# Cross attention's opening in another order, and a wait per pair of folds

## The chip, the cores and the metric

One core of a Trainium2 chip runs the whole program. The metric is the device time of one execution, in microseconds (us); the median of three executions stands for the kernel. TensorE is PE, VectorE DVE, ScalarE ACT, GpSimd POOL, and SyncE (SP) issues the transfers.

## The reference

A transformer block on x (64 batches x 64 rows x 256) with a context of 64 x 256 x 256: cross attention, self attention and a mixture of experts, each added to x. The change touches cross attention alone:

```python
def _L0_xattn_ref(query, key, value, Wq, bq, Wk, bk, Wv, bv, Wo, bo, ln_gamma, ln_beta):
    ...
    q = (query @ Wq + bq).reshape(b, sq, N_HEAD, KEY_DIM)
    k = (key @ Wk + bk).reshape(b, key.shape[1], N_HEAD, KEY_DIM)
    v = (value @ Wv + bv).reshape(b, value.shape[1], N_HEAD, VALUE_DIM)
    scores = jnp.einsum('bhqd,bkhd->bhqk', q, k) / TEMP
    attn = jax.nn.softmax(scores, axis=-1)
    out = jnp.einsum('bhqk,bkhd->bqhd', attn, v).reshape(b, sq, N_HEAD * VALUE_DIM)
    out = out @ Wo + bo + residual
```

Here query is the layer-normalised x, key and value are the context, and there are 16 heads of 64.

## The kernel before, in words

`cross_attention` works on 16 groups of 4 batches (256 rows of x). It never computes k: each head's q is multiplied by that head's rows of Wk ("fold", `do_fold`, giving `qk`), and the scores are `qk` against the transposed context. float32 values are split into a high and a low part (`_hi` written by ACT out of PSUM, `_lo` the rest by DVE), and `exact3` multiplies high by high, high by low and low by high. Every PSUM bank so passes PE, then ACT, then DVE, and is free for PE again when DVE has signalled `freed`. The banks of `ring` (four) are handed out in the order that `ring_order` lists.

A group has eight steps: steps 0 to 3 are heads 0 to 7 of the four batches, steps 4 to 7 heads 8 to 15. A step computes four pairs of heads' scores (`do_scores`), their peaks on DVE (`peaks`), the exponentials on ACT (`exps`), the normalising on DVE, the transposes of the probabilities (`do_pT`, for the step before) and their product with the context (`do_pc`, two steps back). The q of the other half comes at steps 2 and 6 and its folds at steps 3 and 7, so that the scores of steps 0 and 4 follow upon folds. `peaks` needs `qbk`, the part of the scores that the key bias gives (x against `wqb`, the products of Wq and bk summed over each head).

Each engine has a program written out by hand: a part ahead of the groups (setup), then group -1 (`kind == -1`, which prepares group 0), group 0, a loop over groups 1 to 14, group 15 and a tail. An engine takes its instructions in that order, so what waits holds up everything behind it.

The opening before: SP loads all of Wk and Wq (1 MB each), the small vectors (bq twice and bv one element at a time, bo, gamma, beta), bk and bq spread over the partitions, x, the context, Wv and Wo. PE waits for both weights, transposes Wk (L760, 16 transposes, two heads each) and waits until ACT (L397, L404) and DVE (L505, L514) have split all of Wq and Wk, in 16 quarter-sized pieces for Wk. DVE then waits for all eight small loads, Wv and Wo among them (before L608), normalises x (rstd is POOL's, L368; L626), splits the context (L521) and x, and sums the products with bk (L554, L556), all ahead of q's low halves (L537). PE goes through the context's transposes (L802), x's (L878), q (L771), the folds (L815), `qbk` and the scores (L771).

Two places decide what waits for what:

```python
                pe.wait_ge(weights_in, 32)
                ...
                pe.wait_ge(setup_hi, 17)
                pe.wait_ge(setup_lo, 17)
...
                    if b == 0:

                        for h in range(HALF - RING, HALF):
                            if half == 0:
                                wait_freed(pe, g, ("fold", 1, h), -1)
                            else:
                                wait_freed(pe, g, ("fold", 0, h))
```

Of the kernel before, what the change touches and what calls it, by code (L numbers as in the profile page):

```python
# [21 lines left out]
P = 128  # L22
# [20 lines left out]
LINKS_PER_GROUP = 47  # L43

# [53 lines left out]
def ring_order(kind):  # L98
# [35 lines left out]
def cross_attention(nc, t, x1_dram):  # L134
    with ExitStack() as ctx:
# [53 lines left out]
        wstage = pc[:, :, :, :].rearrange("p c h n -> p (c h n)")  # L189
        biases = oT[:, :, :].rearrange("p h n -> p (h n)").rearrange("p (i n) -> p i n", i=2)  # L190
# [5 lines left out]
        weights_in = sem("weights_in")  # L196
        small_in = sem("small_in")
        biases_in = sem("biases_in")
        wqb_done = sem("wqb_done")
        pool_setup = sem("pool_setup")  # L200
# [30 lines left out]
        SPLIT = ("ctxT", "xT", "fold", "pt")  # L231
# [49 lines left out]
        with nc.Block() as block:  # L281
            @block.sync
            def _(sp):
# [10 lines left out]
                sp.dma_start(wstage[:, 0:2048].rearrange("p (c n) -> p c n", c=DC),  # L294
                             t["L0_xattn_Wk"].rearrange("(c p) n -> p c n", p=P)).then_inc(weights_in, 16)
                sp.dma_start(wstage[:, 2048:4096].rearrange("p (c n) -> p c n", c=DC),
                             t["L0_xattn_Wq"].rearrange("(c p) n -> p c n", p=P)).then_inc(weights_in, 16)
                sp.dma_start(bq_low[:, :], t["L0_xattn_bq"].rearrange("(h d) -> d h", d=DK),
                             allow_slow_non_contiguous=True).then_inc(small_in, 16)
                sp.dma_start(bq[:, :], t["L0_xattn_bq"].rearrange("(m p) -> p m", p=P),  # L300
                             allow_slow_non_contiguous=True).then_inc(small_in, 16)
                sp.dma_start(bv[:, :], t["L0_xattn_bv"].rearrange("(m p) -> p m", p=P),
                             allow_slow_non_contiguous=True).then_inc(small_in, 16)
                for tile, name in ((bo, "bo"), (gamma, "ln_gamma"), (beta, "ln_beta")):
                    sp.dma_start(tile[:, :], t[f"L0_xattn_{name}"].partition_broadcast(P)).then_inc(small_in, 16)

                sp.sem_inc(x1_stored, 16)
                for i, name in enumerate(("bk", "bq")):
                    sp.dma_start(biases[:, i], t[f"L0_xattn_{name}"].partition_broadcast(P)).then_inc(biases_in, 16)
                for g in turns(sp):  # L310
                    if g.kind == -1:
                        sp.dma_start(x_in[:, :, :], x_ap(x_tiles, 0)).then_inc(x_loaded, 16)
                        for b in range(GB):
                            load_ctx(g, b)
                        sp.dma_start(wv[:, :, :], t["L0_xattn_Wv"].rearrange("(c p) n -> p c n", p=P)).then_inc(small_in, 16)
                        sp.dma_start(wo[:, :, :], t["L0_xattn_Wo"].rearrange("(m p) n -> p m n", p=P)).then_inc(small_in, 16)
                        continue
# [18 lines left out]
            def _(pool):  # L336
# [33 lines left out]

                for g in turns(pool):
                    if g.kind == -1:
                        rsqrt(g, 0, ln_stats, ln_rstd, 1)
                        for b in range(GB):
                            split_ctx(g, b)
                        continue
# [17 lines left out]
            def _(act):  # L394

                act.wait_ge(weights_in, 32)
                nc.scalar.activation(wq_hi[:, :, :], wstage[:, 2048:4096].rearrange("p (c n) -> p c n", c=DC),  # L397
                                     ACT.Identity).then_inc(setup_hi, 1)
                for j in range(4):
                    act.wait_ge(setup_T, j + 1)  # L400
                    for hp in range(2):
                        src = ring[DK * hp:DK * hp + DK, j, :].rearrange("p (m n) -> p m n", m=2)
                        for low in range(2):
                            nc.scalar.activation(wk_hi[DK * low:DK * low + DK, 4 * j + hp:4 * j + hp + 3:2, :],  # L404
                                                 src, ACT.Identity).then_inc(setup_hi, 1)
# [4 lines left out]
                def ctx_upper(g, b):  # L410
                    bank, _ = wait_filled(act, g, ("ctxT", b))
                    upper(g, None, ctxT_hi[:, b], bank.rearrange("p (c n) -> p c n", c=DC))

# [35 lines left out]
                for g in turns(act):  # L449
                    if g.kind == -1:  # L450
                        for b in range(GB):
                            ctx_upper(g, b)
                        xT_upper(g)
                        for m in range(2):
                            q_upper(g, 1, m)
                        for h in range(HALF):
                            fold_upper(g, 1, h)
                        continue
                    for s in range(STEPS):
# [16 lines left out]
                        if g.cur:  # L476
                            exps(g, s)
                        if b == 2 and (g.next if half else g.cur):
# [14 lines left out]
            def _(dve):  # L493
# [9 lines left out]
                dve.wait_ge(weights_in, 32)  # L503
                dve.wait_ge(setup_hi, 1)
# [1757 lines left out]
```

## Time and profile before

| what | value |
|---|---|
| median of three executions | 2363.28 us (2362.44 to 2363.5) |
| the profiled execution's own time | 2361.46 us |
| its span, first to last instruction | 2359.7 us |
| PE, DVE, ACT, POOL busy | 91%, 67%, 55%, 29% of the span |
| TensorE's granted clock, mean | 0.975 of full speed |
| one group of cross attention in the loop | 89.9 us from one load of x (299.91 us) to the next (389.83 us) |

The table's busy shares are means over stages with different limits. A stage is read by itself: which engine is busy in it without a gap, and, where none is, which wait ended last before each idle engine went on. The profiled execution lies 1.8 us below the median.

### The profile page before, as it was taken

Reading aid. Unit: us, or ns where it says so; the run is one execution under the profiler, and the core shown is the slowest. Engines: PE = TensorE matmul, PEld = TensorE weight load, DVE = VectorE, ACT = ScalarE, POOL = GpSimd, SP = SyncE. Lnnn points to the kernel's source line nnn. Section 1 sums busy time; section 2 is a strip of 40 time slices with the busy share of each in tenths; the row PEclk is TensorE's granted clock in tenths of the full one; section 3 lists DMA queues with packets and bytes.
Section 4 is the critical chain, followed back from the end, with each engine's and each line's share of the span. In section 5 each row is a group of like instructions: output and inputs, shape, how many; then the busy total and the mean of one; then the engine's idle time right before and its main releaser. Section 6 shows DMA issues by size and latency. Waiting matters only on the chain. (4 is left out here: it accounts for less than half of the span.)

```text
span 2359.7 us, 48915 instructions
## 1 busy us (share of the span) xinstructions
PE 2142.0 (91%) x16724; PEld 1864.1 (79%) x16725; DVE 1592.0 (67%) x3520; ACT 1288.2 (55%) x3078; POOL 689.1 (29%) x657
## 2 busy tenths in 40 slices
PE   4899999999999999999999999489997996999997
PEld 4788888888888888888888887367775785888886
DVE  6667668667667667677677675278885755666665
ACT  4655555556556556566565564156665443555554
POOL 1001011011010010010010010167775075777765
PEclk9999999999999999999999999699998998999999
DMA  4000010010010010010010000252224231333332
GB/s 141 5 23 23 9 31 22 9 31 18 13 31 18 13 31 18 13 31 18 13 31 13 18 9 10 59 203 78 78 78 156 76 97 40 52 54 55 54 53 43
DMA packets 102670, 104.39 MB, mean 44 GB/s; under 512 B 14032, under 2 KB 92624, under 8 KB 102608
## 3 DMA queue, kind: packets, MB, share of 16 engines
q1 hardware_dynamic: 86736, 84.62, 11.5%
q0 software_dynamic: 15872, 18.95, 5.0%
q8 instruction: 38, 0.62, 0.1%
q14 instruction: 24, 0.20, 0.0%
HBM read 72.73 MB, written 30.81 MB: 44 GB/s over the span
## 5 line engine op out<-in xcount | busy, mean ns | idle before, releaser
L441 ACT ACTIVATE probs<-scores,nbias 128x256 f32<-128x256 f32 x512 | 236.0, 475 | 181.1 <-DVE nbias L579 179.4
L771 PE MATMUL scores<-ctxT_hi,qk_hi 128*128 128x256 f32 x1024 | 300.1, 293 | 11.8 <-DVE qk_lo L521 10.7
L771 PE MATMUL scores<-ctxT_hi,qk_lo 128*128 128x256 f32 x1024 | 289.6, 283 | 0.0
L771 PE MATMUL scores<-ctxT_lo,qk_hi 128*128 128x256 f32 x1024 | 288.3, 282 | 0.0
L521 DVE TENSOR_TENSOR pT_lo<-ring,pT_hi 128x512 fp32r<-128x512 f32 x256 | 166.4, 687 | 164.3 <-ACT pT_hi L408 163.4
L368 POOL TENSOR_TENSOR rstd<-mv,power 128x2 f32<-128x2 f32 x32 | 22.2, 694 | 723.9 <-DVE mv L621 723.9
L408 ACT ACTIVATE qk_hi<-ring 128x512 fp32r<-128x512 f32 x256 | 139.5, 613 | 154.3 <-PE ring L815 151.5
L771 PE MATMUL ring<-pT_hi,ctx_hi 128*128 128x512 f32 x512 | 207.0, 404 | 10.5 <-DVE ctxT_lo L521 6.1
L521 DVE TENSOR_TENSOR qk_lo<-ring,qk_hi 128x512 fp32r<-128x512 f32 x256 | 159.1, 683 | 78.5 <-ACT qk_hi L408 78.4
L771 PEld LDWEIGHTS scores<-ctxT_hi,qk_hi 128*128 128x128 f32 x1024 | 193.8, 189 | 15.6 <-issue 14.0
L771 PE MATMUL ring<-pT_hi,ctx_lo 128*128 128x512 f32 x512 | 201.9, 394 | 0.0
L771 PE MATMUL ring<-pT_lo,ctx_hi 128*128 128x512 f32 x512 | 200.5, 392 | 0.0
L771 PEld LDWEIGHTS scores<-ctxT_lo,qk_hi 128*128 128x128 f32 x1024 | 194.5, 190 | 0.0
L771 PEld LDWEIGHTS scores<-ctxT_hi,qk_lo 128*128 128x128 f32 x1024 | 192.4, 188 | 0.0
L842 PE MATMUL ring<-ident,probs 128*128 128x128 f32 x1024 | 144.6, 279 | 47.8 <-DVE q_st L537 44.8
L537 DVE SCALAR_TENSOR_TENSOR q_st<-ring,bq_low,q_st 64x256 fp32r<-64x256 f32 x256 | 123.3, 482 | 91.2 <-ACT q_st L425 87.3
L842 PEld LDWEIGHTS ring<-ident,probs 128*128 128x128 f32 x1024 | 114.5, 141 | 80.1 <-DVE q_st L537 54.3
L408 ACT ACTIVATE pT_hi<-ring 128x512 fp32r<-128x512 f32 x256 | 145.3, 616 | 57.0 <-PE ring L842 57.0
L570 DVE TENSOR_REDUCE peak<-scores 128x2 f32<-128x512 f32 x256 | 165.9, 685 | 6.1 <-PE scores L771 6.1
L602 DVE TENSOR_SCALAR probs<-probs,rinv 128x256 f32<-128x256 f32 x512 | 146.3, 350 | 4.5
L447 ACT ACTIVATE pc<-ring 128x512 f32<-128x512 f32 x256 | 140.8, 608 | 9.0 <-PE ring L771 8.3
L815 PE MATMUL ring<-q_st,wk_hi 128*128 128x256 f32 x512 | 137.9, 304 | 6.6 <-DVE qk_lo L521 3.7
(259 smaller groups left out, 5956.6 us busy)
## 6 DMA issues: line engine op xcount, KB each, us to landing
ctx_raw<-in_ctx_dram SPq DMA_DIRECT2D x64, 256.0 KB, 2.7
experts_w<-in_L_ffn_We_dram SPq DMA_DIRECT2D x24, 512.0 KB, 8.2
x_in<-in_x_dram SPq DMA_DIRECT2D x16, 256.0 KB, 2.8
x_again<-in_x_dram SPq DMA_DIRECT2D x16, 256.0 KB, 2.9
x_stream<-z SPq DMA_DIRECT2D x16, 256.0 KB, 2.2
s_x<-x_stream SPq DMA_DIRECT2D x32, 128.0 KB, 2.0
s_x_again<-x_stream SPq DMA_DIRECT2D x32, 128.0 KB, 2.0
x_normalised<-s_xl SPq DMA_DIRECT2D x32, 128.0 KB, 1.7
```

Of the source, the lines that this page charges most:

```text
L368: nc.gpsimd.tensor_tensor(rstd[:, which, :], mv[:, which, :, 1], power[:, :], ALU.pow).then_inc(done, 1)
L408: nc.scalar.activation(out, bank, ACT.Identity).then_inc(hi_done, 1)
L441: nc.scalar.activation(probs[:, s % 2, p, :], scores[:, s % 2, p // 2, (p % 2) * SK:(p % 2 + 1) * SK], ACT.Exp, bias=nbias[:, s % 2, p:p + ...
L447: nc.scalar.activation(out, rows(bank), ACT.Identity).then_inc(free, 1)
L521: nc.vector.tensor_tensor(out, rows(ring[:, k, :]), hi, ALU.subtract).then_inc(freed[k], 1)
L537: last = nc.vector.scalar_tensor_tensor(out=q_st[DK:P, h, :], in0=ring[DK * hp:DK * hp + DK, k, i * GT:(i + 1) * GT], scalar=bq_low[:, tar ...
L570: last = nc.vector.tensor_reduce(peak[:, s % 2, 2 * j:2 * j + 2], scores[:, s % 2, j, :].rearrange("p (i k) -> p i k", i=2), AX_X, ALU.max)
L602: last = nc.vector.tensor_scalar(probs[:, s % 2, p, :], probs[:, s % 2, p, :], rinv[:, s % 2, p:p + 1], None, ALU.mult)
L771: last = nc.tensor.matmul(out, a, b, start=(n == 0), stop=(n == 3 * len(pairs) - 1))
L815: last = nc.tensor.matmul(bank[:, c * GT:(c + 1) * GT], w[:, target * HALF + h, c * P:(c + 1) * P], q_st[:, h, :], start=(n == 0), stop=(n ...
L842: last = nc.tensor.transpose(bank[:, p * P:(p + 1) * P], probs[:, (s - 1) % 2, p, k * P:(k + 1) * P], ident[:, :])
```

## The change

It has seven parts.

1. **Loads** go out in another order: x, half of Wk (heads 0 to 7), half of Wq, bq, bk, the other half of Wq, context 0, bq spread over the partitions, contexts 1 to 3, the other half of Wk, then bv, bo, gamma, beta, Wv and Wo. Each has its own semaphore or waits where it is used.
2. **Wk's transposes** become 64 columns wide (`wk_heads`), 64 instructions where there were 16, and fill whole heads, so that one instruction each of ACT and DVE splits two heads. Heads 0 to 7 are done in group -1, through the four banks of `scores`; heads 8 to 15 in steps 0 and 1 of group 0, through `ring`.
3. **Wq** is split in two halves, the second in steps 0 and 1 of group 0.
4. **The order of group -1**: x, q, the rest of the first half of Wk, context 0, the folds, contexts 1 to 3.
5. **The key-bias sums** leave DVE. POOL does them (`weights_by_bk`): a product of 1024 columns and six additions of halves, three times over, each instruction waiting for the one before.
6. **`qbk` of group 0** moves behind the scores of step 0; DVE waits there for POOL (`wqb_done`).
7. **The waits ahead of the scores** of steps 0 and 4, in every group: each pair of heads waits for its own two folds.

```diff
@@ ring_order
     if kind == -1:
-        out += [("ctxT", b) for b in range(GB)]
         out.append(("xT",))
         out += [("q", 1, m) for m in range(2)]
+        out.append(("ctxT", 0))
         out += [("fold", 1, h) for h in range(HALF)]
-        out.append(("qbk",))
+        out += [("ctxT", b) for b in range(1, GB)]
         return out
...
+        if kind == 0 and s == 0:
+            out.append(("qbk0",))
+        if kind == 0 and s < 2:
+            out += [("wk", 2 * s), ("wk", 2 * s + 1)]
@@ POOL
+                def weights_by_bk(c):
+
+                    src = wq_raw[:, c, :] if c < DC else biases[:, 1]
+                    nc.gpsimd.tensor_tensor(products[:, 0], src, biases[:, 0], ALU.mult).then_inc(wqb_step, 1)
+                    pool.wait_ge(wqb_step, WQB_STEPS * c + 1 + (c == DC))
+                    n = DK // 2
+                    parts = products[:, 0].rearrange("p (h d) -> p h d", d=DK)
+                    for i in range(WQB_STEPS - 1):
+                        out = parts[:, :, 0:n] if n > 1 else wqb[:, c, :].unsqueeze(2)
+                        nc.gpsimd.tensor_tensor(out, parts[:, :, 0:n], parts[:, :, n:2 * n], ALU.add).then_inc(wqb_step, 1)
+                        pool.wait_ge(wqb_step, WQB_STEPS * c + i + 2 + (c == DC))
+                        n //= 2
...
                     if g.kind == -1:
                         rsqrt(g, 0, ln_stats, ln_rstd, 1)
+                        pool.wait_ge(wq_in[0], 16)
+                        pool.wait_ge(wq_in[1], 16)
+                        pool.wait_ge(bk_in, 16)
+                        for c in range(DC):
+                            weights_by_bk(c)
...
+                        pool.wait_ge(bq_wide_in, 16)
+                        weights_by_bk(DC)
@@ ACT, group 0
+                        if g.kind == 0 and s < 2:
+                            for i in range(2 * s, 2 * s + 2):
+                                wk_upper(g, i)
+                        if g.kind == 0 and s == 0:
+                            wq_upper(1)
@@ DVE, group 0
+                        if s == 0 and g.kind == 0:
+
+                            dve.wait_ge(wqb_done, 2)
+                            keep_qbk(g, ("qbk0",))
+                            wait_freed(dve, g, ("qbk0",))
+                            dve.wait_ge(small_in, 16 * 6)
...
+                        if g.kind == 0 and s < 2:
+                            for i in range(2 * s, 2 * s + 2):
+                                wk_lower(g, i)
+                        if g.kind == 0 and s == 1:
+                            wq_lower(1)
@@ PE
+                def wk_heads(bank, h):
+
+                    for e in range(2):
+                        for c in range(DC):
+                            for low in range(2):
+                                last = nc.tensor.matmul(
+                                    bank[low * DK:(low + 1) * DK, (e * DC + c) * P:(e * DC + c + 1) * P],
+                                    wk_raw[:, c, (h + e) * DK:(h + e + 1) * DK], ident[:, :], start=True, stop=True)
+                    return last
...
                     for p in range(PAIRS):
+                        if b == 0:
+
+                            for h in (2 * p, 2 * p + 1):
+                                if half == 0:
+                                    wait_freed(pe, g, ("fold", 1, h), -1)
+                                else:
+                                    wait_freed(pe, g, ("fold", 0, h))
...
                     if g.kind == -1:
-                        for b in range(GB):
+                        do_xT(g)
+                        pe.wait_ge(wq_lo_done, 1)
+                        do_q(g, 1)
+                        for j in range(2, 4):
+                            wk_heads(scores[:, j // 2, j % 2, :], 2 * j).then_inc(setup_T, 1)
+                        do_ctxT(g, 0)
+                        pe.wait_ge(setup_lo, 4)
+                        do_fold(g, 1, range(HALF))
+                        for b in range(1, GB):
                             do_ctxT(g, b)
-                        do_xT(g)
-                        do_q(g, 1)
-                        do_fold(g, 1, range(HALF))
-                        pe.wait_ge(wqb_done, 1)
-                        do_qbk(g)
                         continue
...
+                        if g.kind == 0 and s == 0:
+                            pe.wait_ge(wqb_done, 1)
+                            do_qbk(g, ("qbk0",))
+                        if g.kind == 0 and s < 2:
+                            for i in range(2 * s, 2 * s + 2):
+                                do_wkT(g, i)
```

DVE's order from the start to group 0's first peaks, before. L514 is Wk's low half, L608 to L626 the layer norm, L554 and L556 the key-bias sums, L537 q's low half:

```order
L505 TENSOR_TENSOR wq_lo<-pc,wq_hi 128x2048 [waits setup_hi,weights_in]
L514 TENSOR_TENSOR wk_lo<-ring,wk_hi 64x2x256 [waits setup_hi]
...
L608 BN_STATS stats<-x_in 128x6 [waits x_loaded,small_in]
...
L521 TENSOR_TENSOR ctxT_lo<-ring,ctxT_hi 128x512 [waits hi_done] x4
L521 TENSOR_TENSOR xT_lo<-ring,xT_hi 128x512 [waits hi_done]
L554 TENSOR_TENSOR probs<-pc,oT 128x1024 [waits biases_in]
L556 TENSOR_REDUCE wqb<-probs 128x16 [waits wqb_step]
...
L537 SCALAR_TENSOR_TENSOR q_st<-ring,bq_low,q_st 64x256 [waits hi_done]
```

The same stretch of DVE now:

```order
L651 BN_STATS stats<-x_in 128x6 [waits x_loaded]
...
L569 TENSOR_TENSOR wq_lo<-pc,wq_hi 128x2x512 [waits wq_hi_done]
L575 TENSOR_TENSOR xT_lo<-ring,xT_hi 128x512 [waits hi_done]
L697 TENSOR_TENSOR wk_lo<-scores,wk_hi 128x512 [waits setup_hi] x2
L595 SCALAR_TENSOR_TENSOR q_st<-ring,bq_low,q_st 64x256 [waits hi_done,bq_in]
...
L697 TENSOR_TENSOR wk_lo<-scores,wk_hi 128x512 [waits setup_hi] x2
L575 TENSOR_TENSOR ctxT_lo<-ring,ctxT_hi 128x512 [waits hi_done]
L575 TENSOR_TENSOR qk_lo<-ring,qk_hi 128x8x64 [waits hi_done] x8
L575 TENSOR_TENSOR ctxT_lo<-ring,ctxT_hi 128x512 [waits hi_done] x3
L632 SCALAR_TENSOR_TENSOR qbk<-ring,wqb 64x2x8 [waits filled3,wqb_done]
```

The layer norm stands first and waits for x alone; 16 quarter pieces of Wk's low half became 4 whole ones here; the sums are gone, and `qbk` waits for POOL instead.

PE in the loop, behind the transposes of the probabilities at the end of step 3, where the scores of step 4 start, before:

```order
L842 MATMUL ring<-ident,probs 128x128 [waits freed3]
L842 MATMUL ring<-ident,probs 128x128 x3
L257 REGISTER_ALU
L788 REGISTER_ALU [waits freed1,freed0]
L771 MATMUL scores<-ctxT_hi,qk_hi 128x256 [waits exp_done]
```

And now, up to the fourth pair's first matmul:

```order
L905 MATMUL ring<-ident,probs 128x128 [waits freed3]
L905 MATMUL ring<-ident,probs 128x128 x3
L844 REGISTER_ALU
L834 MATMUL scores<-ctxT_hi,qk_hi 128x256 [waits exp_done]
...
L269 REGISTER_ALU
L834 MATMUL scores<-ctxT_hi,qk_hi 128x256 [waits freed1,freed0]
```

`freed1` and `freed0` are the banks of the last two folds. Their wait moved from ahead of the first pair to ahead of the fourth, behind 18 matmuls.

## Rows read from the trace of the kernel before

**Rows 1.** Windows, core 0: busy PE, PEld, DVE, ACT, POOL; granted clock, DMA share, GB/s.

```profile
0.00:50.00 50.00, 20.83 (x104) 19.02 (x105) 34.42 (x52) 23.77 (x40) 9.83 (x16) 0.97 0.53 165
...
210.00:1380.00 1170.00, 1117.24 (x7705) 978.69 (x7705) 812.28 (x2019) 676.61 (x1781) 116.41 (x130) 1.00 0.07 21
```

**Rows 2.** Timeline of the opening: start us, us, engine, line, operation [idle before <-releaser].

```profile
8.53 1.91 ACT L397 ACTIVATE wq_hi<-pc 128x2048 fp32r<-128x2048 f32 x1 [6.43 <-DMA pc<-in_L_xattn_Wq_dram]
...
8.55 3.68 PE L760 MATMUL ring<-ident,pc 128*128 128x128 f32 x16 [8.55 <-DMA pc<-in_L_xattn_Wq_dram]
...
10.55 2.29 DVE L505 TENSOR_TENSOR wq_lo<-pc,wq_hi 128x2048 fp32r<-128x2048 f32 x1 [10.41 <-ACT wq_hi L397]
...
12.81 11.49 DVE L514 TENSOR_TENSOR wk_lo<-ring,wk_hi 64x512 fp32r<-64x512 f32 x16
...
26.92 0.75 DVE L608 BATCH_NORM_STATS2 stats<-x_in 128x6 f32<-128x256 f32 x2 [2.62 <-DMA wo<-in_L_xattn_Wo_dram]
...
29.20 2.02 DVE L626 TENSOR_SCALAR xln<-x_in,mv,rstd 128x256 f32<-128x256 f32 x2 [0.93 <-POOL rstd L368]
...
32.09 1.08 PE L878 MATMUL ring<-ident,xln 128*128 128x128 f32 x4 [4.05 <-DVE ctxT_lo L521]
...
33.22 0.60 ACT L408 ACTIVATE xT_hi<-ring 128x512 fp32r<-128x512 f32 x1 [4.54 <-PE ring L878]
...
34.59 0.58 PE L771 MATMUL ring<-xT_hi,wq_hi 128*128 128x256 f32 x1 [1.41 <-DVE xT_lo L521]
...
40.12 1.92 ACT L425 ACTIVATE q_st<-ring,bq 64x256 fp32r<-64x256 f32 x4 [0.64 <-PE ring L771]
...
40.66 3.98 DVE L537 SCALAR_TENSOR_TENSOR q_st<-ring,bq_low,q_st 64x256 fp32r<-64x256 f32 x8
...
42.69 0.39 PE L815 MATMUL ring<-q_st,wk_hi 128*128 128x256 f32 x1 [2.61 <-DVE q_st L537]
...
48.42 0.17 PE L771 MATMUL ring<-wqb_hi,xT_hi 128*128 128x16 f32 x1
...
50.33 0.36 PE L771 MATMUL scores<-ctxT_hi,qk_hi 128*128 128x256 f32 x1 [0.51 <-DVE qk_lo L521]
```

**Rows 3.** TensorE's waits, 0 to 1450 us: total us, times, longest.

```profile
PE scores L771 <- DVE qk_lo L521: 10.7, 15, 0.7
...
PE scores L771 <- issue: 1.2, 2, 0.6
```

**Rows 4.** Timeline of one later group: last six qk_lo, the scores behind them.

```profile
353.93 3.68 DVE L521 TENSOR_TENSOR qk_lo<-ring,qk_hi 128x512 fp32r<-128x512 f32 x6 [2.62 <-ACT qk_hi L408]
...
357.85 0.38 PE L771 MATMUL scores<-ctxT_hi,qk_hi 128*128 128x256 f32 x1 [0.73 <-DVE qk_lo L521]
...
360.83 0.60 PE L802 MATMUL ring<-ident,ctx_raw 128*128 128x128 f32 x4
```

**Rows 5.** Transfers of the first 60 us: KB each, us from issue to landing.

```profile
pc<-in_L_xattn_Wk_dram SPq DMA_DIRECT2D x1, 1024.0 KB, 4.8
```

**Rows 6.** Timeline of SyncE's queue in the opening.

```profile
0.82 0.45 SPq L294 DMA_DIRECT2D pc<-in_L_xattn_Wk_dram  x1
...
2.60 2.22 SPq L300 DMA_DIRECT2D bq<-in_L_xattn_bq_dram  x1
```

**Rows 7.** Timeline of TensorE: the value projection, 64 columns wide.

```profile
326.93 3.67 PE L857 MATMUL ring<-pc,wv 128*64 128x256 f32 x32
```

**Rows 8.** Timeline of group 0: constants kept, third step's exponentials.

```profile
52.81 0.75 DVE L589 SCALAR_TENSOR_TENSOR qbk<-ring,wqb 64x16 f32<-64x16 f32 x4
...
66.89 0.47 ACT L441 ACTIVATE probs<-scores,nbias 128x256 f32<-128x256 f32 x1 [3.72 <-DVE nbias L579]
```

**Rows 9.** GpSimd, groups by line and shape, whole program: busy us, mean ns.

```profile
L1243 POOL TENSOR_TENSOR s_probs<-s_probs,s_rinv 128x1024 f32<-128x1024 f32 x32 | 60.9, 1905 | 0.2 <-DVE s_rinv L1406 0.2
...
L354 POOL TENSOR_TENSOR ctx_lo<-ctx_raw,ctx_hi 128x512 fp32r<-128x512 f32 x34 | 43.5, 1279 | 2.7
...
L1214 POOL TENSOR_TENSOR s_rstd<-s_mv,s_power 128x1 f32<-128x1 f32 x64 | 35.8, 559 | 27.3 <-DVE s_mv L1340 27.3
```

More of the change, by code:

```diff
@@ L43 @@
 LINKS_PER_GROUP = 47
+WQB_STEPS = 7
 def placed(nc, ctx, name, shape, dt):
@@ L230, in cross_attention @@
         ring_turns = Turns(ring_order, -1, GROUPS)
-        SPLIT = ("ctxT", "xT", "fold", "pt")
+        SPLIT = ("ctxT", "xT", "fold", "pt", "wk")
         hi_turns = Turns(lambda k: [i for i in ring_order(k) if i[0] in SPLIT or i[0] == "q"], -1, GROUPS)
@@ L394, in _, with wq_upper, first_wk_upper @@
             def _(act):
[L396 to L399, printed above, removed]
-                    act.wait_ge(setup_T, j + 1)
[L401 to L405, printed above, removed]
+                def wq_upper(half):
+                    act.wait_ge(wq_in[half], 16)
+                    cols = slice(half * HALF * DK, (half + 1) * HALF * DK)
+                    nc.scalar.activation(wq_hi[:, :, cols], wq_raw[:, :, cols], ACT.Identity).then_inc(wq_hi_done, 1)
+                def first_wk_upper(j):
+                    act.wait_ge(setup_T, j + 1)
+                    nc.scalar.activation(wk_hi[:, 2 * j:2 * j + 2, :],
+                                         scores[:, j // 2, j % 2, :].rearrange("p (e n) -> p e n", e=2),
+                                         ACT.Identity).then_inc(setup_hi, 1)
+                for j in range(2):
+                    first_wk_upper(j)
+                wq_upper(0)
                 def upper(g, key, out, bank):
@@ L501, in link, with wq_lower @@
                     dve.wait_ge(dve_step, chain[0] + chain[1])
[L503 to L516 removed]
+                def wq_lower(half):
+                    dve.wait_ge(wq_hi_done, half + 1)
+                    cols = slice(half * HALF * DK, (half + 1) * HALF * DK)
+                    nc.vector.tensor_tensor(wq_lo[:, :, cols], wq_raw[:, :, cols], wq_hi[:, :, cols],
+                                            ALU.subtract).then_inc(wq_lo_done, 1)
                 def lower(g, key, out, hi, rows):
@@ L776, in do_scores @@
                     half, b = divmod(s, GB)
-                    if b == 0:
-                        for h in range(HALF - RING, HALF):
-                            if half == 0:
-                                wait_freed(pe, g, ("fold", 1, h), -1)
-                            else:
-                                wait_freed(pe, g, ("fold", 0, h))
                     if half == 0:
@@ L918, in _ @@
                             do_scores(g, s)
+                        if g.kind == 0 and s == 0:
[4 more added lines that the diff above has]
+                                do_wkT(g, i)
+                        if g.kind == 0 and s == 2:
+                            pe.wait_ge(wq_lo_done, 2)
+                        if g.kind == 0 and s == 3:
+                            for i in range(4):
+                                wait_freed(pe, g, ("wk", i))
                         if half == 1 and g.next:
```

144 lines of the change are left out of this document (76 added, 68 removed).

## The prediction

> **What bounds the kernel now.** I read the windows by stage first. In the long middle of cross attention TensorE is busy 1117 of 1170 us, and in the first 50 us only 20.8, while DVE is busy 34.4 [rows 1]. So the opening is a chain through several engines, and the groups behind it run at TensorE's pace. Whatever brings group 0 forward moves everything behind it forward, as later stages wait for no clock time.
>
> The opening's timeline gives that chain [rows 2]. Wk and Wq are in at 8.5 us. ACT splits all of Wq (1.91 us), DVE its low part (2.29) and then Wk's low part in 16 pieces until 24.3 (11.49); TensorE has transposed Wk by 12.2 and stands. Only then does DVE look at x, and it waits until Wo, the last load of all, has landed (26.92). x normalised, its transpose, q (34.59), q's halves on ACT and DVE, the folds (42.69), `qbk` and the first scores at 50.33 follow. Nearly all of it waits for DVE or for a load that is not needed yet.
>
> In the groups I read TensorE's list of waits. Ahead of scores there are 15 for `qk_lo` with 10.7 us together, and two put down to issue, 1.2 us [rows 3]. The timeline of one group shows one: the last six `qk_lo` run from 353.93 to 357.61, and the first matmul of step 4 follows at 357.85 after 0.73 us of idleness [rows 4].
>
> **Loads.** Before, the first MB is in 4.8 us after its issue at 0.82, so at 5.6 [rows 5, 6], the second at 8.5 [rows 2]: 2.9 us per MB. In the new order x (0.25 MB) is in at 3.4, the half of Wk (0.75 MB in all) at 4.9, the half of Wq (1.25 MB) at 6.3. bk and the second half of Wq complete 2.25 MB, 9.2 us, and element-by-element loads of bq lie ahead of them. One such issue took 2.22 us [rows 6]; between nothing and 2.2 I take 1.3, so 10.5.
>
> **To q.** The layer norm takes 2.28 us to its rstd (26.92 to 29.20) and 2.02 for `xln` [rows 2]: 7.7. TensorE first does 16 of the new 64-column transposes from 4.9. Sixteen of 128 columns took 3.68 us [rows 2], while 32 matmuls of 64 columns took 3.67 though they move 256 columns each, twice as many [rows 7]: neighbours of 64 overlap. So I take half, 1.84 (ends: 1.84 and 3.68), until 6.8, then x's transpose (1.08) until 8.8. ACT: last `wk_hi` until 7.6 (0.6 after a hand-over of 0.2), half of `wq_hi` until 8.6 (1.0 of the 1.91), `xT_hi` 0.6 until 9.5 with its hand-over. DVE: half of `wq_lo` 1.15 and `xT_lo` 0.6, q at 10.7. At the long end of the transposes it is 12.5.
>
> **q to folds.** From q's first matmul (34.59) to ACT's end on the second half (40.12 + 1.92) are 7.45 us [rows 2]: 18.2. DVE's half of `q_st` is 2.0 of 3.98, 20.3. Two of the four `wk_lo` (0.61 each by [rows 4]) follow; the other two lie under TensorE's q. The folds begin at 21.5, not at 42.69: 21.2 us earlier.
>
> **Folds to scores.** Before 7.64 us [rows 2], of which `qbk` is 1.4 (48.42 to 50.33 less 0.51 idle). Now `qbk` is gone from here and 12 transposes of the context come in, 3.2 us at the rate of four in 1.08, partly under DVE's folds. I take 8.2 us: scores at 29.7, **20.6 us earlier**.
>
> **What the opening gives back.** The first three steps of group 0 wait for answers from DVE and ACT, so what is put between costs. (a) `qbk` runs behind step 0's scores, not beside: 1.4 + 0.75 for keeping it [rows 8] = 2.1. (b) Between the exponentials of step 0 and its normalising stand two `wk_hi` (1.1) and the last `wk_lo` (0.8 with the hand-over): 1.9. (c) In step 1 the same, and half of `wq_lo` (1.15) ahead of the normalising; they overlap a little: 2.6. The transposes of the second half of Wk, 2 to 4 us on TensorE, lie in its wait for the probabilities. Sum 6.6, so step 2's exponentials start 14.0 us before 66.89 [rows 8].
>
> **POOL's sums.** One pass is 2032 columns in seven instructions, each waiting for the last. No row shows additions of narrow pieces. Lower end: 1905 ns for 1024 columns [rows 9] and no start cost, 3.8 us. Upper end: 1279 ns for 512, and for each instruction the whole 559 ns that one column takes [rows 9], 9.0 us. I take the rate of the 512 columns, the same kind of operation, 2032 x 2.5 ns = 5.1, and half the 559 as start (a power costs more than a sum), 2.0: together 7.1. Three passes and four small operations are 22.4 us: done at 32.9. DVE needs it when step 0's scores (2.98 us, from 357.85 to 360.83 [rows 4]) and `qbk` are done, 29.7 + 3.0 + 1.4 = 34.1. So it is hidden by 1.2 us and costs nothing; at the upper end it is done at 39.7 and 5.6 us late. What it takes off DVE lay beside q's matmuls and is in the times above. POOL's context splits now come after the sums, well ahead of step 2's use.
>
> Here a rule of the Trainium skill speaks against the change. The GPSIMD Engine Reference ("4.1 Engine selection") wants elementwise work with two inputs on VectorE, as GpSimd takes about twice as long. The trace agrees with the rate: 1279 ns for 512 columns is 2.5 ns each [rows 9]. By its measured addition of 2048 columns, 4497 ns, an estimate for a pass is 4.5 us plus the starts, a little below mine.
>
> **The wait per pair.** The last fold's `qk_lo` ends at 357.61. Without the wait the first pair could start at 357.1; the fourth, behind 18 matmuls (three quarters of 2.98 us), stands at 359.3, when its folds are long done. So the idle time goes: 10.7 less 0.5 for the opening's own, and 1.2 [rows 3]: **11.4 us**, over 16 groups. DVE gains less than TensorE in step 4, for it has work of its own; but the next thing TensorE waits for, q's low half in step 6, hangs on its own q matmuls and comes forward with them. The three extra waits in step 0 are satisfied: nothing.
>
> **Sum.** 20.6 - 6.6 + 11.4 = 25.4 us. The profiled execution took 2361.46, which gives 2336.1; the median lies 1.8 higher: **2338 us**. No change means within 0.2%, 4.7 us, about what a measurement of this kernel can tell.
>
> **Rivals.**
> - *POOL becomes the bound*, 20%. Passes of 9 us, or POOL and DVE holding each other up: the two `xln` took 2.02 us beside POOL's casts [rows 2], and normalising in steps 0 and 1 now meets POOL's splits. Up to 5.6 + 1 us: 2344. Against it: 1.2 us of slack and passes priced in the middle. The skill's page SBUF — State Buffer ("Who interferes with whom") calls the port pair of the two engines an exclusive lock; whether the 2.02 us are that, no row here tells.
> - *The wait moves*, 10%. TensorE starts step 4 earlier and waits as much longer for the next answer of DVE. For it: DVE has less idleness than ACT; against it: nothing else waits between step 4 and step 6. 2338 + 11.4 = 2349.
> - *The opening gives less*, 5%: group 0's first steps at half the clock. The scores of two steps, 2.98 us each, would take 6 us more: 2344. Against it: the granted clock is 0.97 over the first 50 us [rows 1], gaps and all.
> - *The opening gives more*, 11%: TensorE's small work hides altogether and (b) and (c) halve: 2332.
> - *Slower*, 3%. POOL's narrow strided additions cost far more than the row says. All is lost when three passes are late by 25.4 us beyond the slack of 1.2: a pass of 7.1 + 26.6 / 3 = 16.0 us. At 18 us it is 2363 + 6 = 2369. Against it: seven instructions would need 2.3 us each, and most have under 130 columns.
> - *Nothing*, 3%: some load or buffer that I overlooked starts group 0 when it did.
>
> My forecast has 48%. The range, 2330 to 2351, takes in all but the last two and the tail of the first: above 2351 are about 9%, below 2330 some 5%. Faster by over 0.2%: 0.94, within: 0.03, slower: 0.03.
>
> **What would show it.** q's first matmul near 10.7 us, the first fold near 21.5, the first scores near 29.7, POOL's sums done near 33, step 2's exponentials near 53. In the groups, no `qk_lo` wait ahead of scores and a period of 89.2 in place of 89.9 us. The prediction is wrong if DVE waits for `wqb` in group 0, if TensorE's waits for q's low half grow by what the scores lose, or if the opening ends later than 56 us by that mark.

## The result, and the profile after

The changed kernel takes 2419.15 us, the kernel before 2362.02 us (medians of 8 runs each, side by side). The ratio is 1.024, with an interval of 1.023 to 1.0253: **slower by 57 us**, where the prediction had 24 us faster. The profiled execution has a span of 2416.7 us.

The first scores come 20.1 us earlier, where 20.6 had been forecast. Rows of the changed kernel's timeline, with the same columns as [rows 2]:

```profile
3.65 0.75 DVE L651 BATCH_NORM_STATS2 stats<-x_in 128x6 f32<-128x256 f32 x2 [3.51 <-DMA x_in<-in_x_dram]
...
5.23 3.68 PE L819 MATMUL scores<-ident,pc 128*64 128x128 f32 x32 [5.23 <-DMA pc<-in_L_xattn_Wk_dram]
...
12.49 0.55 PE L834 MATMUL ring<-xT_hi,wq_hi 128*128 128x256 f32 x1 [2.54 <-DVE xT_lo L575]
...
13.27 2.37 POOL L390 TENSOR_TENSOR probs<-pc,oT 128x1024 f32<-128x1024 f32 x1 [7.37 <-DMA pc<-in_L_xattn_Wq_dram]
...
17.80 1.97 PE L819 MATMUL scores<-ident,pc 128*64 128x128 f32 x32
...
23.21 0.39 PE L878 MATMUL ring<-q_st,wk_hi 128*128 128x256 f32 x1 [2.85 <-DVE wk_lo L697]
...
30.20 0.36 PE L834 MATMUL scores<-ctxT_hi,qk_hi 128*128 128x256 f32 x1
...
31.96 0.22 POOL L396 TENSOR_TENSOR wqb<-probs 128x16 f32<-128x16 f32 x1
...
52.77 0.47 ACT L491 ACTIVATE probs<-scores,nbias 128x256 f32<-128x256 f32 x1 [5.08 <-DVE nbias L622]
```

x's statistics start at 3.65, not at 26.92, and the first scores at 30.20, not at 50.33 [rows 2]. The exponentials of step 2 start at 52.77 instead of 66.89 [rows 8]: 14.1 us earlier. SyncE loads the second group's x at 88.73, before at 102.55. So 13.8 us have been gained when the loop begins.

They are lost behind that, group after group. SyncE's load of x comes once in each group, so the starts of these loads give the period. Here are two of them, twelve groups apart, from SyncE's timeline of the kernel before and then of the changed one:

```profile
210.05 0.38 SPq L321 DMA_DIRECT2D x_in<-in_x_dram  x1
...
1289.21 0.37 SPq L321 DMA_DIRECT2D x_in<-in_x_dram  x1
```

```profile
195.73 0.38 SPq L337 DMA_DIRECT2D x_in<-in_x_dram  x1
...
1343.47 0.37 SPq L337 DMA_DIRECT2D x_in<-in_x_dram  x1
```

So a group takes **89.93 us** before and **95.65 us** now. I had forecast 89.2. DVE's timeline at the turn from one group to the next:

```profile
303.35 1.29 DVE L575 TENSOR_TENSOR pT_lo<-ring,pT_hi 128x512 fp32r<-128x512 f32 x2 [0.31 <-ACT pT_hi L453]
304.55 0.17 DVE L643 RECIPROCAL rinv<-rsum 128x4 f32<-128x4 f32 x1
304.76 1.14 DVE L645 TENSOR_SCALAR probs<-probs,rinv 128x256 f32<-128x256 f32 x4
310.43 1.29 DVE L613 TENSOR_REDUCE peak<-scores 128x2 f32<-128x512 f32 x2 [4.53 <-issue]
...
315.57 1.29 DVE L575 TENSOR_TENSOR pT_lo<-ring,pT_hi 128x512 fp32r<-128x512 f32 x2 [3.46 <-ACT pT_hi L453]
```

and TensorE's, where the loss reaches the engine that sets the pace:

```profile
305.70 0.29 PE L834 MATMUL scores<-ctxT_hi,qk_lo 128*128 128x256 f32 x1
...
308.12 0.39 PE L834 MATMUL ring<-pT_lo,ctx_hi 128*128 128x512 f32 x1
308.35 0.39 PE L834 MATMUL ring<-pT_hi,ctx_lo 128*128 128x512 f32 x1
...
312.21 0.28 PE L834 MATMUL scores<-ctxT_hi,qk_lo 128*128 128x256 f32 x1
316.97 0.77 PE L834 MATMUL ring<-pT_hi,ctx_hi 128*128 128x512 f32 x1 [4.48 <-DVE pT_lo L575]
317.53 0.63 PE L834 MATMUL ring<-pT_lo,ctx_hi 128*128 128x512 f32 x1
317.96 0.63 PE L834 MATMUL ring<-pT_hi,ctx_lo 128*128 128x512 f32 x1
...
320.94 0.62 PE L834 MATMUL ring<-pT_hi,ctx_hi 128*128 128x512 f32 x1
321.37 0.42 PE L834 MATMUL ring<-pT_lo,ctx_hi 128*128 128x512 f32 x1
```

The last scores of step 0 are done at 305.99 (first of TensorE's rows), and DVE has finished normalising step 7 at 305.90. Yet its next instruction, step 0's peaks, starts at 310.43, behind 4.53 us of "issue", idle time in which it waited for nothing that the profile shows. The peaks are late, so are the exponentials and `pT_lo`, and TensorE stands 4.48 us. After that its matmuls follow each other at 0.43 us (317.53, 317.96) instead of 0.23 (308.12, 308.35) until 321.4: it is back from the wait at the lower of its two clock levels, which costs another 2 us. Together that accounts for the 6 us of a group.

The windows of the changed kernel show the clock in the stretch with the wait and in the one behind it (columns as in [rows 1]):

```profile
308.00:326.00 18.00, 13.52 (x84) 11.87 (x84) 8.44 (x23) 7.77 (x24) 3.80 (x4) 0.81 0.08 19
326.00:344.00 18.00, 16.65 (x117) 13.99 (x114) 10.12 (x25) 8.60 (x22) 0.00 (x0) 1.00 0.07 26
```

The lists of waits of the changed kernel, between 60 and 1500 us (total us, times, longest), show that it is so at each turn of the loop. In the same list of the kernel before there is nothing like the first line, and `pT_lo` holds TensorE up twice, 4.4 us in all:

```profile
DVE peak L613 <- issue: 57.9, 13, 4.7
PE ring L834 <- DVE pT_lo L575: 56.9, 13, 4.6
```

Thirteen is the number of times that the loop over 14 groups branches back; 13 times the 5.72 us between the two periods are 74 us, and less the 14 of the opening 60, which is the 57 of the result but for 3 us. What the profile does show of such an idle time is among the DMA queues. In the window from 300 to 390 us, the changed kernel has the second line; the kernel before has only a line like the first:

```profile
q1 hardware_dynamic: 1561, 1.52, 5.7%
q14 instruction: 5, 0.04, 0.2%
```

So something fetches five packets of instructions, 8 KB each, in every group, and in the kernel before nothing does (between 400 and 1300 us it has no instruction packet at all). DVE's loop body has the same 264 instructions in both. But the sums by GpSimd and the fewer, larger pieces took 17 instructions out of DVE's program ahead of the loop: counted in the built program, the body starts at instruction 192 instead of 209.

**Theory F128**: DVE's code comes in blocks of 128 instructions, 8 KB. A body that lies in three blocks stays loaded. Across a fourth it no longer does, and after each branch back DVE waits for code. Rivals: **P**, the wait per pair lets TensorE run into DVE or ACT elsewhere in the group; **O**, the new order of the opening or the turns of the ring cost it; **F256**, as F128 with blocks of 256. Two more were added after the first runs: **A**, only the place of the body's first instruction (its head) counts; **S**, a badly placed head counts in any body of over 256 instructions, and where the body ends does not.

### The profile page after: what moved, and what is told of

Read it like the earlier page. It is cut to its first block and busy times, and to the rows that moved or that the text cites. A ratio compares the mean times of both kernels' runs of the same rounds, so it can differ in the third digit from the quotient of the medians.

```text
span 2416.7 us, 49183 instructions
## 1 busy us (share of the span) xinstructions
PE 2170.7 (90%) x16836; PEld 1885.4 (78%) x16837; DVE 1573.4 (65%) x3504; ACT 1283.1 (53%) x3071; POOL 704.9 (29%) x681
## 5 line engine op out<-in xcount | busy, mean ns | idle before, releaser
L834 PE MATMUL ring<-pT_hi,ctx_hi 128*128 128x512 f32 x512 | 217.8, 425 | 67.5 <-DVE pT_lo L575 61.5
L834 PE MATMUL ring<-pT_hi,ctx_lo 128*128 128x512 f32 x512 | 210.3, 411 | 0.0
L834 PE MATMUL ring<-pT_lo,ctx_hi 128*128 128x512 f32 x512 | 210.0, 410 | 0.0
L834 PEld LDWEIGHTS ring<-pT_hi,ctx_hi 128*128 128x128 f32 x512 | 102.1, 199 | 93.8 <-DVE pT_lo L575 64.2
```

The source lines that it names most:

```text
L834: last = nc.tensor.matmul(out, a, b, start=(n == 0), stop=(n == 3 * len(pairs) - 1))
```

## Experiments

### Eight instructions that do nothing

```diff
+        dve_pad = sem("dve_pad")
...
                 chain = [None, 0]
                 per = {}
+                for _ in range(8):
+                    dve.sem_inc(dve_pad, 1)
```

> The changed kernel with eight semaphore increments, of a semaphore that nobody reads, ahead of DVE's program of cross attention. They compute nothing; they move DVE's loop body from the 192nd to the 200th of its instructions. Theory F (after each backward branch DVE waits for code, because its 264-instruction body now lies across one block of code more): no instruction packets in the steady groups, no idle time ahead of step 0's peaks, a group every 89.2 us instead of 96, so 2338 us (2330 to 2346). Theory P (the wait per pair lets TensorE run into DVE or ACT at another place of each group) and theory O (the order of the opening or the turns of the ring cost it): eight increments change nothing, 2419 us, a group every 96 us.

Measured: 2341.04 us, ratio to before 0.9917 (0.99 to 0.9933), period 89.45 us. Eight instructions more, and the kernel is **78 us faster** than without them. The issue waits and the instruction packets of the groups are gone. P and O fall, as by them eight increments change nothing. With four increments, the body from 196:

> The changed kernel with four increments instead of eight: loop body from 196. It only narrows where the edge lies. A body of 264 crosses the block too many for 7 places of its first instruction out of 128; 192 is one of them and 200 is none. Either 2417 us with code waits, or 2341 us without.

2339.34 us (median of two), ratio 0.9903 (0.9883 to 0.9923), period 89.43. The edge lies between 192 and 196.

### One part of the change at a time

On the kernel before, the wait per pair alone:

```diff
-                    if b == 0:
-                        for h in range(HALF - RING, HALF):
...
                     for p in range(PAIRS):
+                        if b == 0:
+                            for h in (2 * p, 2 * p + 1):
...
```

> The kernel before with one part of the change alone: scores wait for the folds pair by pair. DVE's program is as before, its loop body starts at its 209th instruction. F: no code waits, the period falls from 89.9 to 89.2 us, sum 11.4 us faster, so 2351 us (2347 to 2356). P: the loss comes with the pair wait, so about 2362 + 14 x 6.3 - 11 = 2440 us, and 96 us a group. O: as F here.

2352.73 us, 0.9967 (0.9957 to 0.9978), period 89.42. And the other way round, the changed kernel with eight increments and the wait for all folds put back:

> The changed kernel with the eight increments, and with the scores' wait for all folds put back: the new opening without the wait per pair. F: this is the opening's worth alone, 2362 - 14 = 2348 us (2344 to 2353), about 11 us more than with the pair wait. P: the loss goes with the pair wait, so it is 2348 us as well, but then the run with increments and pair wait stays at 2419. O: 2430 us.

2347.18 us, 0.9948 (0.9932 to 0.9965), period 89.91, the second group's x at 88.96. So the opening is worth 13.8 us, and the pair wait 8.2 us on the kernel before and 6.1 on the changed one; the periods fall by the same 0.5 us in both, so the runs don't tell these two apart. Where the rest of the forecast 11.4 went is in TensorE's waits. First the kernel before, 0 to 1450 us, then the kernel with the pair wait alone, whole program:

```profile
PE ring L771 <- DVE xT_lo L521: 1.4, 1, 1.4
```

```profile
PE ring L771 <- DVE xT_lo L521: 4.2, 16, 1.4
```

The 10.7 us in 15 waits that stood ahead of scores [rows 3] are gone from the second list. In their place 15 waits for `xT_lo` have come, 2.8 us together, beside the one of the opening. In the window of one group of the changed kernel with eight increments, 375.63 to 465.08:

```profile
PE ring L908 <- DVE q_st L598: 2.6, 2, 1.3
PE ring L837 <- DVE ctxT_lo L578: 0.4, 1, 0.4
PE ring L881 <- DVE qk_lo L578: 0.2, 1, 0.2
PE ring L837 <- DVE xT_lo L578: 0.2, 1, 0.2
```

The 0.7 us ahead of step 4 are gone, and 0.2 have come back ahead of step 6's q, which finds x's low half not yet there. The period falls from 89.91 us with the wait for all folds to 89.45, by about 0.5 us.

### The same loss in the kernel before

111 increments ahead of DVE's program of the kernel before put its body at 320, which is 192 + 128.

> The kernel before with 111 increments of an unread semaphore ahead of DVE's program: its loop body starts at instruction 320 = 192 + 128. If the blocks that are fetched hold 128 instructions (theory F128) the body lies in them as in the changed kernel: a wait of 4 to 5 us after each branch, five instruction packets a group, 2362 + 14 x 6 = about 2446 us (2430 to 2460), plus under 5 us for running the increments. If they hold 256 (theory F256), the body lies otherwise (second block, near its middle): no waits, 2362 to 2366 us. P and O: 2362 to 2366 us as well.

2438.55 us, ratio 1.0332 (1.0315 to 1.035), period 96.15 us, five instruction packets a group. Its waits:

```profile
PE ring L774 <- DVE pT_lo L524: 61.9, 15, 4.6
```

The loss of the changed kernel appears without any of the change in it, so it is the place of the code alone. It appears with the body 128 instructions further on. Blocks of 256 could explain 192 against 196 only if 192 lay just below the start of a block; 320 would then lie near the middle of one, with the whole body in two blocks and no wait: F256 falls.

### Is it the head's place or the body's span?

Two ways. The first shortens the body, with its head where the changed kernel has it:

```diff
-                    for p in range(PAIRS):
-                        last = nc.vector.tensor_scalar(probs[:, s % 2, p, :], probs[:, s % 2, p, :],
-                                                       rinv[:, s % 2, p:p + 1], None, ALU.mult)
-                    last.then_inc(probs_done, 1)
+                    wide = rinv[:, s % 2, :].unsqueeze(2).to_broadcast([P, PAIRS, SK])
+                    nc.vector.tensor_tensor(probs[:, s % 2], probs[:, s % 2], wide, ALU.mult).then_inc(probs_done, 1)
```

> The changed kernel with a shorter loop on DVE: the four multiplications that normalise a step's probabilities are one multiplication of 1024 columns by a broadcast factor, so the body has 240 instructions instead of 264. 24 increments of an unread semaphore ahead of it put its first instruction back at 192, where the changed kernel has it. F128 (the body lies across one 128-instruction block more than fits with the one fetched ahead): at 192 a body of 240 ends before the fourth block, so no code waits: 2335 to 2345 us; DVE does a step's normalising in 1.2 to 1.3 us for 1.4, off the path, which may give a few us more. Rival theory A (only the place of the body's first instruction matters, so close to the end of a block that the fetch behind the branch comes late): the place is that of the changed kernel, so it stays at 2415 to 2420 us.

2350.77 us, 0.9951 (0.9934 to 0.9967), period 89.98. No instruction packets between 212 and 1300 us: A falls, the span decides. The time is still 10 us over that with eight increments, above the 2335 to 2345 expected. A likely reason is the wide instruction itself. DVE's groups between 300 and 1200 us, first of this kernel, then of the one with eight increments:

```profile
L648 DVE TENSOR_TENSOR probs<-probs,rinv 128x1024 f32<-128x1024 f32 x80 | 98.0, 1225 | 2.7
```

```profile
L648 DVE TENSOR_SCALAR probs<-probs,rinv 128x256 f32<-128x256 f32 x321 | 91.7, 350 | 2.8
```

I had read the small ones as four times 350 ns. They overlap: 91.7 us busy for 80 steps are 1.15 us a step, less than the 1.22 of the one wide instruction. That is 0.6 us more in a group's eight steps, and the period is 0.5 us longer; that the one makes the other was not tested.

The second way lengthens the body of the kernel before:

```diff
+                    if g.kind == 1:
+                        for _ in range(96):
+                            dve.sem_inc(dve_pad, 1)
                     for s in range(STEPS):
```

> The kernel before with 96 increments of an unread semaphore inside DVE's loop body, at its head: body of 360 instructions from the 209th. From the runs at 192 (code waits) and 196 (none), an instruction counted 192 to 195 here stands close below a multiple of 128 in the code as fetched, so the 209th stands 13 to 16 into a block. F128: 16 + 360 = 376 is below 384, three blocks: no instruction packets in the groups. The increments themselves cost time at the head of each group, up to some 0.05 us each by no row of ours, so 2362 to 2430 us; the run is the control for the next. Rival theory S (what matters is only a body longer than 256 instructions and a bad place of its head): no packets either.

> As the run before it, with 116 increments: body of 380 instructions. F128: 13 + 380 = 393 is above 384, the body lies in four blocks: five instruction packets a group, and 4 to 6 us a group more than with 96, some 60 to 85 us in all. S (the head's place alone): the head is where it was, no packets, and only 20 increments more, under 15 us in all.

2506.61 us (1.062, 1.0603 to 1.0638), period 100.35, no instruction packets with 96; 2579.39 us (1.0931, 1.0912 to 1.0949), period 105.80, five packets a group with 116. S falls. Increments are not free: with 96 the peaks of step 0 wait up to 8.5 us, 88 ns each. I had allowed 0.05 us each and at most 2430 us for the first run, which missed that by 77 us; the comparison of the two runs does not hang on it. Twenty more are 1.8 of the 5.4 us between the two periods, and the rest, 3.7, is what the fourth block costs here. The two lists of waits, 96 first:

```profile
DVE peak L571 <- issue: 117.9, 14, 8.5
```

```profile
DVE peak L571 <- issue: 181.9, 14, 13.4
```

The runs that place the body in one table. The third column is worked out. If a block starts where the edge lies, between 192 and 196, the code as loaded is numbered 60 to 63 higher than the built program, as 256 is a multiple of 128 (only the remainder by 128 matters). So 60 to 63 are added to the first column, the remainder by 128 is taken, and the length is added.

```
body from  length  ends, counted from its     packets    period   us
                   first block's start        a group
196        264     264 to 267                 0          89.43    2339.3
200        264     268 to 271                 0          89.45    2341.0
202        264     270 to 273                 0          89.43    2341.0  (sums by DVE)
209        264     277 to 280                 0          89.93    2362.0  (before)
192        240     364 to 367                 0          89.98    2350.8
209        360     373 to 376                 0          100.35   2506.6  (96 inside)
192        264     388 to 391                 5          95.65    2419.2  (changed)
320        264     388 to 391                 5          96.15    2438.6
209        380     393 to 396                 5          105.80   2579.4  (116 inside)
```

Everything up to 376 runs without fetches in the steady groups, everything from 388 on fetches. Three blocks of 128 end at 384.

The Trainium skill has the mechanism, on the page "Runtime: NRT & Kernel Launch", "Instruction fetch mechanics": "A taken branch whose target isn't in the current 2-page window forces a DMA fetch of the target page before execution can continue". These runs agree with the mechanism and disagree with the size, and here the measurement decides: by the page's blocks of 256 instructions the bodies from 320 and the one with 116 inside would lie in two, and both waited. With the body from 192 its count comes out right: three blocks of 256, where 209 lies in two.

### The sums put back on DVE

> The changed kernel with one part undone: the key-bias sums by DVE again (three multiplications and three reductions, 2.8 us a pair, beside q's matmuls and behind the folds), not by GpSimd. No increments: the sums put DVE's loop body at instruction 202 by themselves. F128: no code waits, so what the sums had cost the changed kernel most was their leaving DVE's program; the opening is later by what of two passes and the split, 6.3 us, is not hidden beside q, 2 to 6 us: 2343 to 2348 us. A: no code waits either. A theory that GpSimd's sums and not code hold the changed kernel up would give the same, so it speaks only together with the increments' run.

2340.98 us, 0.9913 (0.9896 to 0.9929), period 89.43: the same as with the eight increments, and my 2 to 6 us were too much. The exponentials of step 2, with the sums by DVE, and with them by GpSimd and eight increments:

```profile
54.95 0.47 ACT L466 ACTIVATE probs<-scores,nbias 128x256 f32<-128x256 f32 x1 [5.07 <-DVE nbias L606]
```

```profile
53.59 0.48 ACT L492 ACTIVATE probs<-scores,nbias 128x256 f32<-128x256 f32 x1 [5.08 <-DVE nbias L625]
```

GpSimd's sums bring 1.4 us by this mark and 0.4 by the second group's x (90.17 against 89.76). The second mark lies at 88.46 with four increments and at 89.76 with eight, so 0.4 says nothing, and the times show no gain either. Yet ten of the 17 instructions had come out of DVE's program for them: with the sums back the body starts at 202.

### The loads alone

```diff
+                sp.dma_start(x_in[:, :, :], x_ap(x_tiles, 0)).then_inc(x_loaded, 16)
                 sp.dma_start(wstage[:, 0:2048].rearrange("p (c n) -> p c n", c=DC),
...
-                dve.wait_ge(small_in, 16 * 8)
+                dve.wait_ge(bq_in, 32)
```

> The kernel before with the order of the loads alone: x first in SP's queue, and DVE waits ahead of x's statistics for bq alone, for the other small tensors and Wv and Wo only in group 0. DVE's wk_lo, until 24.3, are then what is late: the statistics start at 24.3 instead of 26.9, and all behind is 2.6 us earlier: 2359.5 us (2357 to 2362). So of the opening's 14 us the loads alone give under 3, and the rest comes with the halves. Against it: Wk and Wq land 0.8 to 1 us later behind x, which takes a third of it back.

2361.49 us, 1.0006 (0.9997 to 1.0016): no gain. I had put ACT's own wait for bq at the head of its program:

```profile
10.35 1.28 ACT L399 ACT_TABLE_LOAD   x1 [10.19 <-DMA bq<-in_L_xattn_bq_dram]
11.64 1.91 ACT L399 ACTIVATE wq_hi<-pc 128x2048 fp32r<-128x2048 f32 x1
```

`wq_hi`, at 8.53 before [rows 2], waited 3.1 us longer for a small tensor, with ACT's table load ahead of it. So the wait was moved to q's halves:

> The load-order run again, with ACT's wait for bq put where bq is first read, ahead of q's halves. In the run before, that wait stood at the head of ACT's program and held its table load and wq_hi until bq's element-by-element load was in, 3.1 us. Without it Wk and Wq are in at 9.8 (by that run's row) instead of 8.5, DVE's wk_lo end at 25.6, and the statistics start there instead of at 26.9: 1.3 us earlier, so 2360.5 us (2358.5 to 2361.5), hardly to be told from no change. If the loads alone are worth more than 3 us, the layer norm did not wait for DVE's halves as I read it.

2360.50 us, 0.9992 (0.9982 to 1.0001). The statistics start at 25.13 and the second group's x is loaded at 101.85, 0.7 us earlier. The order of the loads by itself gives under a microsecond by this mark (1.5 us by the times, with an interval that reaches no change), since DVE's 16 `wk_lo` are late next (13.61 to 25.10 here). So the rest of the 13.8 us of the opening comes with the halves and the new order of the work; those were not tried apart.

### Taking x's half first

TensorE's q in step 6 waits for `xT_lo`, so on the changed kernel with four increments DVE took that ahead of its `ctxT_lo`:

```diff
-                        if half == 1 and g.next:
+                        if half == 1 and g.next and s != 6:
                             ctx_lower(g, b)
                         if s == 6 and g.next:
                             xT_lower(g)
+                            ctx_lower(g, b)
```

> The changed kernel with four increments, and DVE's low half of x transposed taken ahead of that of the context in step 6, for which TensorE's q now waits 0.2 us in each group. DVE's low part of the context takes 0.69, so that wait should go: 14 x 0.2 = 2.8 us at most, if nothing waits for the context's part: 2336.5 us (2335 to 2340). If 2339 as with the increments alone, the 0.2 us only moves on.

2340.90 us, 0.9909 (0.9893 to 0.9926), period 89.51: no gain. TensorE's waits between 300 and 1300 us, with the swap and without it:

```profile
PE ring L838 <- DVE ctxT_lo L578: 7.7, 22, 0.4
```

```profile
PE ring L837 <- DVE ctxT_lo L578: 4.5, 11, 0.4
...
PE ring L837 <- DVE xT_lo L578: 2.1, 11, 0.2
```

What `xT_lo` had cost, 2.1 us, `ctxT_lo` costs now, 3.2: the wait only moves.

## Why the prediction was wrong, step by step

- *What bounds it, and the opening.* The chain was right, its sizes in part by luck. The 16 narrow transposes took 3.68 us, the long end, not 1.84, and q began at 12.49, as given for that end. The folds began at 23.21 for 21.5; from there to the first scores it was 7.0 us for the 8.2 taken, so these came at 30.20 for 29.7.
- *A misread row.* That two narrow matmuls pass in the time of one was read from [rows 7]: 32 matmuls in 3.67 us. But `do_v` issues 16 matmuls there, and each stands in the trace as two records when it is 64 columns wide, as the 16 of `wk_heads` do (x32 in the second row of the result). As TensorE's first work, 16 narrow transposes took the 3.68 us of 16 wide ones [rows 2]; the halving had no ground.
- *`xln`.* 2.02 us were taken from [rows 2], where GpSimd splits the context meanwhile. With GpSimd idle it took 0.74. The time did not show, as TensorE was busy with the transposes until 8.9.
- *Given back.* 20.1 us at the first scores, 14.1 left at step 2's exponentials; 20.6 and 14.0 had been forecast.
- *GpSimd's sums.* Hidden, as forecast, and done at 32.5 for 32.9, but by two misses that cancel. They began at 13.27, not at 10.5, since the second half of Wq, for which they waited, was issued only at 7.42, behind bk's issue of 3.69 us. A pass took 6.2 us for the 7.1 taken (2.37 for the product, 3.35 for five additions, 0.22 for the last one of 16 columns, and the gaps), three of them 2.8 us less. From 13.27 the forecast 22.4 us would have ended at 35.7, behind the 34.67 at which DVE took up `qbk`.
- *The wait per pair.* The mechanism was right, the size not: 6.1 to 8.2 us for 11.4. Seven tenths went per group, two came back ahead of step 6. That is the rival "the wait moves" in part; the sentence that q's low half "comes forward" with the scores was wrong, as q hangs on DVE's `xT_lo`.
- *The sum.* Without the waits for code it would have been 2339.3 to 2341.0 us (increments), against 2338.
- *The step that failed.* "Whatever brings group 0 forward moves everything behind it forward", and with it "a period of 89.2 in place of 89.9": both take an instruction's time as independent of where it stands in the program. The change took instructions out of DVE's opening, I counted what they cost and gained there, and never asked where the loop landed. The runs showed in its place that the loop, its body unchanged, takes 95.65 us a turn where it lies in four blocks of code and 89.45 where it lies in three: 78 us in all, which turn 21 us faster into 57 us slower. The prediction's only rival that made the kernel slower, a pass of GpSimd of over 16 us, was another mechanism, and its 3% were far too few. The moved start of the loop should have been a rival of its own. Which way it would go could not have been settled from the trace of before, which shows no fetch in the steady groups and so neither the size of a block nor how far the loaded code is numbered ahead of the built program.

What stays open is why five packets are fetched when the body lies in four blocks; one block fetched ahead would make five, but no run tells that apart. Open is also why the first 16 narrow transposes took 3.68 us and the next 16 1.97. In between, q's matmuls start 0.21 us apart, and the same size in the scores from 30.20 on starts 0.12 apart, so TensorE worked until 17.8 at about half the later pace. The granted clock of the windows, the column behind POOL's, does not show it:

```profile
5.20:8.90 3.70, 3.67 (x33) 3.37 (x34) 0.74 (x2) 0.60 (x1) 0.69 (x1) 1.00 0.76 136
12.40:17.80 5.40, 5.31 (x25) 5.20 (x25) 1.41 (x3) 1.88 (x4) 4.38 (x3) 1.00 1.06 349
17.80:19.80 2.00, 2.00 (x34) 1.83 (x34) 1.66 (x4) 1.86 (x4) 1.61 (x6) 1.00 0.89 116
```

## What to carry to other kernels

When a loop's period changes though nothing in its body did, look for instruction packets in a window of one period and for idle time put down to issue behind the backward branch; if both are there, shift that engine's program by a few instructions before touching the work. An edit ahead of a loop is priced only once it is known that the loop still lies in as many blocks of code as before: here four increments of an unread semaphore, or the sums left on DVE, are worth some 78 us and make the same change 0.9903 or 0.9913 of the time before. How many records a trace holds for one instruction is worth a count before a rate is read from it. A wait taken off the engine that sets the pace is worth what the next wait leaves of it, here 0.5 of 0.7 us a group.

## What the runs showed of the hardware

- DVE's loop of 264 instructions runs without fetching when it lies in three blocks of 128 and fetches five packets of 8 KB a turn when it lies in four; DVE stands 4.5 us, and the loop is 6.2 us longer, as TensorE's next matmuls follow at 0.43 instead of 0.23 us after its own wait of 4.48.
- A semaphore increment on DVE costs about 88 ns, in a row of 96.
- A matmul 64 columns wide stands as two records in the trace, one 128 wide as one; 16 of either kind, as transposes, took 3.68 us in the opening.
- DVE's two `xln` took 2.02 us beside GpSimd's split of the context and 0.74 with GpSimd idle.
- Four multiplications of 256 columns take 1.15 us on DVE, one of 1024 columns by a broadcast factor 1.22.
- GpSimd's additions, each waiting for the last, took 1272 ns for 512 columns, 736 for 256, 321 for 64 and 217 for 16.
